# A two-block graph attention kernel on one core: in the first block's heads, seven instead of six of ten tiles take their second row by an accumulating DMA, with four buffers instead of three

## The chip, the core and the metric

The kernel runs on one core of a Trainium2 chip, as one program. A core has a matrix engine (PE), a vector engine (DVE), an activation engine (ACT), GpSimd (POOL) and a sync engine (SP), each with its own instruction stream; they meet at semaphores. DMAs are issued here by SP and by POOL, and run on 16 DMA engines. The metric is the device time of the program in microseconds (us); lower is better.

## The reference

Two graph attention blocks with a residual and a layer norm after each, on 1250 nodes and 20,000 edges (self loops are added). One attention layer is

```
h = (x @ W).reshape(n, heads, out_c)
al_s = einsum('nhc,hc->nh', h, a_src)
al_d = einsum('nhc,hc->nh', h, a_dst)
e = leaky_relu(al_s[src] + al_d[dst], 0.2)
m = segment_max(e, dst, n)
ex = exp(e - m[dst])
z = segment_sum(ex, dst, n)
alpha = ex / (z[dst] + 1e-16)
out = segment_sum(h[src] * alpha[:, :, None], dst, n)
```

The first block has a layer of 8 heads of 96 features, `elu`, and a layer of one head of 768; the second block has 4 heads of 512 and again one of 768. Then `x = layernorm(x + block(x))`.

## The kernel before

**Dense attention.** The edges are turned once into a dense matrix of counts, 1250 sources by 1250 destinations. Sources are cut into ten tiles (`T` = 10) of `P` = 125, which lie on the partitions; the destinations (`N` = 1250) are the columns. For each head and each tile the kernel makes the weights of all 125 x 1250 pairs, multiplies them by the counts, and PE sums the tiles, with the head's features `h0[:, t, g, :]` as stationary operand. `h0` lies in `hreg`, 128 columns for each tile and head, of which the first 96 (`CA`) are features, column 96 is one (its product is the sum z), and the other 31 are spare; before, all 32 are set to one in `scores_0` (L1570).

**Two ways to a tile's weights.** The exponent is max(p0 + rest, p1) + low: p0 and p1 are rows over the destinations, the same on all partitions, and `al_rest` and `al_low` are one number for each source.
- *Taken* tiles: DVE makes the maximum of both rows (`sub`, L1749), with the rows in `p_b`, into one of two buffers.
- *Summed* tiles: ACT makes relu(0.8 (al_dst + al_src)) from the row `ad_b` (`relu`, L1333) into a buffer `r_slot`, and POOL issues a DMA that adds p1 to it (L496; `accum_op=ALU.add`, 610.4 KB, the row read from `p_rows` in DRAM for each of the 125 partitions, or, in head 0, from `p_b`).

In both ways ACT then takes the exponential in place (`exp`, L1345; a taken tile's waits for `sub_done`, a summed tile's for its DMA's `add_done`), and DVE multiplies it by the counts into `a32` (`mul`, L1760), for which PE waits.

**The order in a head.** It is written out by hand in `weights_of_head`, once for ACT and once for DVE; `SUMMED` lists the summed tiles, and `TAKEN_AT` says before which `mul` DVE makes which `sub`. Heads 0 to 6 sum tiles 0, 1, 2, 7, 8, 9. With three buffers, ACT writes the relus of tiles 0, 1, 2 at the start of the head, POOL adds to them (called the first burst here), and the relus of tiles 7, 8, 9 follow once the `mul` of tiles 0, 1, 2 has freed the buffers (the second burst). DVE goes through the ten `mul`s in order of the tiles, then through the row maxima for the head after next (`maxima`, L1625, ten of 1250 columns), then to the next head. Beside these, ACT and DVE finish the features of the head before (`z_out`, `elu_exp`, `elu_relu`, `elu_high`; `elu_scale`, `elu_sum`, `elu_low`). The last head sums only 7, 8, 9 and issues these three at its start.

**Rows by SP.** In each head SP loads `p_b` for the next head once every DMA of the head's summed tiles has landed (`row_of_m`, L597), the row of al_src for the maxima (L585), and `ad_b` once the head's relus are done (L578).

## Time and profile before

| | |
|---|---|
| time, median of 3 runs | 1688.58 us (1687.0 to 1690.87) |
| profiled execution: time | 1674.38 us |
| profiled execution: span | 1672.4 us |
| PE busy | 1421.2 us (85%) |
| DVE busy | 1165.8 us (70%) |
| ACT busy | 621.6 us (37%) |
| POOL busy | 123.8 us (7%) |
| mean granted clock of PE | 0.923 of full speed |

The trace comes from one execution of its own, 14 us shorter than the median of the timed ones. Times inside the trace count from the start of its span. "Busy" is the sum of an engine's instructions; matmuls are pipelined, and their ends are modelled. The heads of the first block lie between 268 and 608 us. A timeline merges alike instructions in a row (x3); its bracket gives the idle time of the engine before the first of them, and what ended it.

### The profile page before, as it was taken

Reading aid. Unit: us, or ns where it says so; the run is one execution under the profiler, and the core shown is the slowest. Engines: PE = TensorE matmul, PEld = TensorE weight load, DVE = VectorE, ACT = ScalarE, POOL = GpSimd, SP = SyncE. Lnnn points to the kernel's source line nnn. Section 1 sums busy time; section 2 is a strip of 40 time slices with the busy share of each in tenths; the row PEclk is TensorE's granted clock in tenths of the full one; section 3 lists DMA queues with packets and bytes.
Section 4 is the critical chain, followed back from the end, with each engine's and each line's share of the span. In section 5 each row is a group of like instructions: output and inputs, shape, how many; then the busy total and the mean of one; then the engine's idle time right before and its main releaser. Section 6 shows DMA issues by size and latency. Waiting matters only on the chain.

```text
span 1672.4 us, 21239 instructions
## 1 busy us (share of the span) xinstructions
PE 1421.2 (85%) x7734; PEld 976.1 (58%) x7734; DVE 1165.8 (70%) x1764; ACT 621.6 (37%) x772; POOL 123.8 (7%) x199
## 2 busy tenths in 40 slices
PE   5889972787877889699999988899897899998897
PEld 3567662444444468578767544455453458886686
DVE  7788858899999748797347466866767531115974
ACT  3245433577666621161114334534535330000510
POOL 6000000111111100000001000100000010000010
PEclk9999995887888979789899999999998999999899
DMA  3135404788887835114333328267255272110042
GB/s 100 39 111 182 157 2 91 153 171 174 166 177 158 177 97 166 56 29 133 99 103 95 92 75 131 91 113 113 88 87 78 58 175 103 65 44 22 1 120 74
DMA packets 104222, 174.06 MB, mean 104 GB/s; under 512 B 55057, under 2 KB 72265, under 8 KB 101640
## 3 DMA queue, kind: packets, MB, share of 16 engines
q1 hardware_dynamic: 86952, 86.33, 22.3%
q0 software_dynamic: 17184, 86.55, 21.2%
q8 instruction: 58, 0.95, 0.2%
q14 instruction: 28, 0.23, 0.0%
HBM read 130.60 MB, written 38.50 MB: 101 GB/s over the span
## 4 chain that ended last, share of the span: by engine, by line
PE 52%; DVE 23%; DMA 10%; issue 7%; ACT 6%; DVEq 1%; POOL 1%; ACTq 0%; SPq 0%; POOLq 0%
PE PS L775 15%; PE PS L985 10%; PE PS L1070 8%; PE PS L778 7%; DVE ring L1625 5%; PE PS L816 4%; DMA pool_buf<-p_rows 4%; DVE ring L1685 3%; DVE areg L1760 3%; DVE ring L1675 3%; DMA h1s<-hl_out 3%; PE PS L854 2%; DMA pool_buf<-p_b 2%; PE PS L883 2%; DVE areg L1691 1%
## 5 line engine op out<-in xcount | busy, mean ns | idle before, releaser
L1070 PE MATMUL PS<-areg,hreg 125*128 125x375 f16 (+1 forms) x1440 | 270.0, 346 | 13.6 <-DVE pool_buf L1712 9.3
L985 PE MATMUL PS<-hreg,areg 125*125 125x385 f16 (+1 forms) x1200 | 209.8, 335 | 14.3 <-ACT areg L1244 13.0
L1070 PEld LDWEIGHTS PS<-areg,hreg 125*128 125x128 f16 x1440 | 140.6, 99 | 136.3 <-issue 13.4
L883 PE MATMUL PS<-areg,hreg 125*128 125x375 f32 (+1 forms) x480 | 192.1, 558 | 24.7 <-DVE areg L1760 24.6
L985 PEld LDWEIGHTS PS<-hreg,areg 125*125 125x125 f16 x1200 | 166.4, 140 | 56.3 <-issue 13.3
L883 PEld LDWEIGHTS PS<-areg,hreg 125*128 125x128 f32 x480 | 95.7, 206 | 116.8 <-issue 62.4
L1813 DVE CUSTOM_DVE_ANT_0 pool_buf<-PS,pool_buf 125x768 bf16<-125x768 f32 x40 | 36.7, 955 | 134.4 <-ACT hreg L1398 116.8
L775 PE MATMUL PS<-pool_buf 128*125 128x512 f16 x360 | 116.0, 392 | 16.0 <-DVE hreg L1888 15.3
L816 PE MATMUL PS<-areg 128*125 x528 | 109.2, 349 | 17.6 <-issue 10.2
L1237 ACT ACTIVATE ring<-ring,al_low 125x1250 f32<-125x1250 f32 x60 | 80.3, 1338 | 104.4 <-DVE ring L1675 104.1
L1549 DVE TENSOR_SCALAR areg<-areg,p_b 128x1250 f16 x176 | 96.1, 589 | 26.6 <-PE PS L816 17.4
L775 PE MATMUL PS<-areg,ring 128*125 128x384 f16 (+1 forms) x520 | 112.0, 333 | 2.2 <-DMA ring<-h1s 2.2
L816 PEld LDWEIGHTS PS<-areg 128*125 x528 | 71.2, 136 | 54.5 <-issue 38.6
L1625 DVE CUSTOM_DVE_ANT_0 ring<-pool_buf,nomask 125x1250 bf16<-125x1250 f32 x70 | 97.3, 1452 | 0.0
L1398 ACT ACTIVATE hreg<-PS 125x768 f16<-125x768 f32 x20 | 16.2, 811 | 218.0 <-PE PS L775 218.0
L1675 DVE SCALAR_TENSOR_TENSOR ring<-p_b,al_rest 125x1250 f32<-125x1250 f32 x60 | 90.5, 1516 | 0.6
L1685 DVE SCALAR_TENSOR_TENSOR ring<-ring,counts 125x1250 f32<-125x1250 f32 x60 | 87.4, 1456 | 0.5
L775 PE MATMUL PS<-areg,pool_buf 128*125 128x384 f16 (+1 forms) x360 | 87.6, 343 | 0.0
L1691 DVE TENSOR_TENSOR areg<-ring,areg 125x1250 f16<-125x1250 f32 x60 | 87.1, 1456 | 0.0
L1345 ACT ACTIVATE pool_buf<-pool_buf,al_low 125x1250 f32<-125x1250 f32 x45 | 59.8, 1332 | 70.1 <-DMA pool_buf<-p_rows 49.7
L1244 ACT ACTIVATE areg<-ring 125x1250 f16<-125x1250 f32 x60 | 74.7, 1245 | 21.1 <-DVE ring L1685 11.5
L775 PEld LDWEIGHTS PS<-areg,ring 128*125 128x125 f16 (+1 forms) x520 | 72.3, 139 | 17.1 <-DMA ring<-h1s 2.6
(204 smaller groups left out, 2260.1 us busy)
## 6 DMA issues: line engine op xcount, KB each, us to landing
pool_buf<-p_rows POOLq DMA_DIRECT2D x39, 610.4 KB, 11.0
pool_buf<-x1t POOLq DMA_DIRECT2D x38, 375.0 KB, 3.4
p_b<-p_rows SPq DMA_DIRECT2D x10, 1250.0 KB, 6.4
hreg<-in_L_gnn_W SPq DMA_DIRECT2D x48, 256.0 KB, 4.9
h1s<-hl_out SPq DMA_DIRECT2D x28, 312.5 KB, 7.7
ring<-h1s POOLq DMA_DIRECT2D x10, 875.0 KB, 4.7
pool_buf<-in_L_gnn_W SPq DMA_DIRECT2D x32, 192.0 KB, 6.0
w2b_s<-pool_buf SPq DMA_DIRECT2D x32, 192.0 KB, 6.7
```

What stands on the lines that cost most here:

```text
L775: last = nc.tensor.matmul(o, lhs(k, l), rhs(k, 0, c, w), start=k == 0 and l == 0, stop=k == chunks - 1 and l == 1)
L778: last = nc.tensor.matmul(o, lhs(k, 0), rhs(k, 1, c, w), start=False, stop=False)
L816: last = nc.tensor.matmul(PS[0:P, q, 0:w], oh_dst[:, slot * GRP + k, :], oh_src[:, slot * GRP + k, c:c + w], start=False, stop=False)
L883: last = nc.tensor.matmul(PS[:, bank + q, 0:w], h0[0:P, t, g, :], a32[0:P, t, c:c + w], start=t == 0, stop=t == T - 1)
L985: last = nc.tensor.matmul(PS[0:P, b + i, 0:w], ahl[0:P, la, t, d * P:(d + 1) * P], hl2[0:P, lh, t, c:c + w], start=begin and la + lh == 0, ...
L1070: last = nc.tensor.matmul(PS[:, bank + q, 0:w], lhs, ahl[0:P, l, t, c:c + w], start=t == 0 and i == 0, stop=t == T - 1 and i == len(terms) ...
L1237: nc.scalar.activation(ring[0:P, j % 2, :], ring[0:P, j % 2, :], ACT.Exp, bias=al_low[0:P, g % 2, t:t + 1]).then_inc(exp_done, 1)
L1549: nc.vector.tensor_scalar(oh_src[:, slot * GRP + k, :], node_iota, edge_cols[:, bass.ds(g * GRP + k, 1)], None, ALU.is_equal)
L1625: nc.vector.tensor_tensor_reduce(out=junk_[0:P, junk_free(), 0:end - c], in0=row[0:P, c:end], in1=nomask[0:P, t, c:end], scale=1.0, scalar ...
L1675: nc.vector.scalar_tensor_tensor(out=ring[0:P, j % 2, :], in0=p_b[0:P, 0, :], scalar=al_rest[0:P, g % 2, t:t + 1], in1=p_b[0:P, 1, :], op0 ...
L1685: nc.vector.scalar_tensor_tensor(out=to, in0=ring[0:P, j % 2, :], scalar=1.0, in1=counts[0:P, t, :], op0=ALU.min, op1=ALU.mult).then_inc(m ...
L1691: nc.vector.tensor_tensor(ahl[0:P, 1, t, :], ring[0:P, 2 + j % 2, :], ahl[0:P, 0, t, :], ALU.subtract).then_inc(lo_done, 1)
```

## The change

Heads 0 to 6 sum tiles 0, 1, 2, 3, 7, 8, 9, so tile 3 goes from DVE's `sub` to ACT's `relu` and a DMA; the last head sums 6 as well. That makes eight `sub`s fewer, eight relus and eight DMAs more. There are four buffers (`R` = 4): the three of before and `ring[:, 0]`, which a taken tile used. In its place the taken tiles' first buffer is now the spare columns of `h0`: 50 runs of 25 columns, 128 apart. So the memset of L1570 sets only column 96, and the matmuls take 97 instead of 128 columns of the stationary operand. ACT writes four relus at the start of a head; the other three keep their order, but one `exp` later. A relu now waits for the `mul` four summed tiles back.

```diff
-        r_slot = [pool_buf[:, at:at + N] for at in range(2 * F + N, 2 * F + 4 * N, N)]
+        r_slot = [pool_buf[:, at:at + N] for at in range(2 * F + N, 2 * F + 4 * N, N)] + [ring[:, 0, :]]
+        R = len(r_slot)
+        s_slot = [(hreg[:, :].rearrange("p (r c) -> p r c", c=128)[0:P, 0:50, CA + 1:CA + 26],
+                   lambda ap: ap.rearrange("p (r c) -> p r c", c=25)),
+                  (ring[0:P, 1, :], lambda ap: ap)]
...
-        SUMMED = [[0, 1, 2, 7, 8, 9]] * (HA - 1) + [[7, 8, 9]]
+        SUMMED = [[0, 1, 2, 3, 7, 8, 9]] * (HA - 1) + [[6, 7, 8, 9]]
+        SUM_OF = [(g, t) for g in range(HA) for t in SUMMED[g]]
         TAKEN = [[t for t in range(T) if t not in tiles] for tiles in SUMMED]
-        TAKEN_AT = [{0: (3,), 2: (4,), 4: (5,), 5: (6,)}] * (HA - 1) + [{0: (0, 1), 1: (2,), 2: (3,), 3: (4,), 4: (5,), 5: (6,)}]
+        TAKEN_AT = [{0: (4,), 2: (5,), 5: (6,)}] * (HA - 1) + [{0: (0, 1), 1: (2,), 2: (3,), 3: (4,), 4: (5,)}]
...
-                        last = nc.tensor.matmul(PS[:, bank + q, 0:w], h0[0:P, t, g, :], a32[0:P, t, c:c + w],
+                        last = nc.tensor.matmul(PS[0:CA + 1, bank + q, 0:w], h0[0:P, t, g, 0:CA + 1], a32[0:P, t, c:c + w],
...
-                    if r >= 3:
-                        act.wait_ge(mul_done, g * T + SUMMED[g][r - 3] + 1)
-                    elif g >= 1:
-                        act.wait_ge(mul_done, (g - 1) * T + SUMMED[g - 1][r + 3] + 1)
+                    if n >= R:
+                        before, tile = SUM_OF[n - R]
+                        act.wait_ge(mul_done, before * T + tile + 1)
...
-                for r in range(3):
+                for r in range(R):
                     relu(r)
...
                 exp(3)
-                relu(3)
+                exp(4)
                 relu(4)
-                exp(4)
                 relu(5)
+                exp(5)
+                relu(6)
                 if g >= 1:
                     elu_exp(g - 1, CA, g - 1, 2)
                     elu_relu(g - 1, CA, g - 1, 2)
-                for t in range(5, 8):
+                for t in range(6, 8):
                     exp(t)
...
-                nc.vector.memset(h0[:, t, :, CA:128], 1.0)
+                nc.vector.memset(h0[:, t, :, CA:CA + 1], 1.0)
```

ACT's stream in head 1, before, from the exponential of the third tile to the last relu (`pool_buf<-pool_buf,al_low` is the exponential of a summed tile, `ring<-ring,al_low` that of a taken one, `al_rest` marks a relu):

```order
L1345 ACTIVATE pool_buf<-pool_buf,al_low 125x1250 [waits add_done2]
L1264 ACTIVATE zb<-PS 96x375 [waits zp_done]
L1228 ACTIVATE row_out<-PS 20x125 [waits m_stored,mt_done]
L1345 ACTIVATE ring<-ring,al_low 125x1250 [waits sub_done]
L1333 ACTIVATE pool_buf<-pool_buf,al_rest 125x1250 [waits mul_done] x2
L1345 ACTIVATE ring<-ring,al_low 125x1250 [waits sub_done]
L1333 ACTIVATE pool_buf<-pool_buf,al_rest 125x1250 [waits mul_done]
```

The same stretch after the change (lines moved by 4 or 5; `hreg` holds a taken tile, and `ring<-pool_buf,al_rest` is a relu into the fourth buffer):

```order
L1349 ACTIVATE pool_buf<-pool_buf,al_low 125x1250 [waits add_done1]
L1269 ACTIVATE zb<-PS 96x375 [waits zp_done]
L1233 ACTIVATE row_out<-PS 20x125 [waits m_stored,mt_done]
L1349 ACTIVATE pool_buf<-pool_buf,al_low 125x1250 [waits add_done2]
L1349 ACTIVATE hreg<-hreg,al_low 125x50x25 [waits sub_done]
L1337 ACTIVATE ring<-pool_buf,al_rest 125x1250 [waits mul_done]
L1337 ACTIVATE pool_buf<-pool_buf,al_rest 125x1250 [waits mul_done]
L1349 ACTIVATE ring<-ring,al_low 125x1250 [waits sub_done]
L1337 ACTIVATE pool_buf<-pool_buf,al_rest 125x1250 [waits mul_done]
```

The instruction behind `row_out` now waits for a DMA instead of DVE, and two exponentials instead of one stand ahead of the first of the later relus.

DVE's stream in the same head, before, from the first `sub` to the last:

```order
L1749 SCALAR_TENSOR_TENSOR ring<-p_b,al_rest 125x1250 [waits mul_done,pb_in]
L1760 SCALAR_TENSOR_TENSOR areg<-pool_buf,counts 125x1250 [waits a_used,exp_done] x2
L1749 SCALAR_TENSOR_TENSOR ring<-p_b,al_rest 125x1250 [waits mul_done]
L1760 SCALAR_TENSOR_TENSOR areg<-pool_buf,counts 125x1250 [waits a_used,exp_done]
L1712 TENSOR_TENSOR ring<-PS,zb 96x500 [waits zb_done]
L1712 TENSOR_TENSOR ring<-PS,zb 96x375 x2
L1760 SCALAR_TENSOR_TENSOR areg<-ring,counts 125x1250 [waits a_used,exp_done]
L1749 SCALAR_TENSOR_TENSOR ring<-p_b,al_rest 125x1250 [waits mul_done]
L1760 SCALAR_TENSOR_TENSOR areg<-ring,counts 125x1250 [waits a_used,exp_done]
L1749 SCALAR_TENSOR_TENSOR ring<-p_b,al_rest 125x1250 [waits mul_done]
```

And after:

```order
L1755 SCALAR_TENSOR_TENSOR hreg<-p_b,al_rest 125x50x25 [waits mul_done,pb_in]
L1766 SCALAR_TENSOR_TENSOR areg<-ring,counts 125x1250 [waits a_used,exp_done]
L1766 SCALAR_TENSOR_TENSOR areg<-pool_buf,counts 125x1250 [waits a_used,exp_done]
L1755 SCALAR_TENSOR_TENSOR ring<-p_b,al_rest 125x1250 [waits mul_done]
L1766 SCALAR_TENSOR_TENSOR areg<-pool_buf,counts 125x1250 [waits a_used,exp_done]
L1717 TENSOR_TENSOR ring<-PS,zb 96x500 [waits zb_done]
L1717 TENSOR_TENSOR ring<-PS,zb 96x375 x2
L1766 SCALAR_TENSOR_TENSOR areg<-pool_buf,counts 125x1250 [waits a_used,exp_done]
L1766 SCALAR_TENSOR_TENSOR areg<-hreg,counts 125x1250 [waits a_used,exp_done]
L1755 SCALAR_TENSOR_TENSOR hreg<-p_b,al_rest 125x50x25 [waits mul_done]
```

Of four `sub`s three are left; the first and the third write the spare columns, and the `mul` of tile 3 (the one behind L1717) reads a summed tile.

## Rows read from the trace of the kernel before

**Rows 1.** Windows of heads 5, 6: length; busy PE, PEld, DVE, ACT, POOL; clock; DMA share; GB/s.

```profile
469.00:509.20 40.20, 30.68 (x94) 17.57 (x94) 39.00 (x50) 27.47 (x28) 4.99 (x6) 0.83 0.82 170
509.20:548.70 39.50, 29.72 (x92) 16.96 (x91) 38.99 (x49) 27.27 (x27) 5.00 (x6) 0.83 0.79 156
```

**Rows 2.** Timeline of DVE in head 6.

```profile
509.20 1.46 DVE L1760 SCALAR_TENSOR_TENSOR areg<-pool_buf,counts 125x1250 f32<-125x1250 f32 x1 [0.73 <-ACT pool_buf L1345]
...
525.71 1.52 DVE L1749 SCALAR_TENSOR_TENSOR ring<-p_b,al_rest 125x1250 f32<-125x1250 f32 x1
527.14 2.83 DVE L1760 SCALAR_TENSOR_TENSOR areg<-pool_buf,counts 125x1250 f32<-125x1250 f32 x2
...
548.69 1.46 DVE L1760 SCALAR_TENSOR_TENSOR areg<-pool_buf,counts 125x1250 f32<-125x1250 f32 x1 [0.23 <-ACT pool_buf L1345]
```

**Rows 3.** Timeline of ACT in head 6: start, length, operation, idle before it.

```profile
507.83 1.34 ACT L1345 ACTIVATE pool_buf<-pool_buf,al_low 125x1250 f32<-125x1250 f32 x1 [1.78 <-DMA pool_buf<-p_rows]
509.07 3.78 ACT L1333 ACTIVATE pool_buf<-pool_buf,al_rest 125x1250 f32<-125x1250 f32 x3
...
521.21 1.34 ACT L1345 ACTIVATE pool_buf<-pool_buf,al_low 125x1250 f32<-125x1250 f32 x1 [6.50 <-DMA pool_buf<-p_rows]
...
525.15 1.34 ACT L1345 ACTIVATE pool_buf<-pool_buf,al_low 125x1250 f32<-125x1250 f32 x1 [2.00 <-DMA pool_buf<-p_rows]
...
528.00 1.34 ACT L1345 ACTIVATE pool_buf<-pool_buf,al_low 125x1250 f32<-125x1250 f32 x1 [1.15 <-DMA pool_buf<-p_rows]
...
529.77 1.32 ACT L1345 ACTIVATE ring<-ring,al_low 125x1250 f32<-125x1250 f32 x1
531.00 2.55 ACT L1333 ACTIVATE pool_buf<-pool_buf,al_rest 125x1250 f32<-125x1250 f32 x2
...
547.32 1.34 ACT L1345 ACTIVATE pool_buf<-pool_buf,al_low 125x1250 f32<-125x1250 f32 x1 [1.76 <-DMA pool_buf<-p_rows]
```

**Rows 4.** Timeline of POOL: the DMA that opens the second burst, heads 0, 1, 5, 6.

```profile
291.82 0.82 POOL L496 DMA_DIRECT2D pool_buf<-p_b  x1 [17.57 <-ACT pool_buf L1333]
...
333.30 0.83 POOL L496 DMA_DIRECT2D pool_buf<-p_rows  x1 [16.28 <-ACT pool_buf L1333]
...
492.43 0.83 POOL L496 DMA_DIRECT2D pool_buf<-p_rows  x1 [18.45 <-ACT pool_buf L1333]
...
532.61 0.83 POOL L496 DMA_DIRECT2D pool_buf<-p_rows  x1 [18.63 <-ACT pool_buf L1333]
```

**Rows 5.** Windows of the two DMA bursts of head 6 and the gap between.

```profile
509.00:526.40 17.40, 9.04 (x36) 6.11 (x34) 17.03 (x31) 8.61 (x11) 2.51 (x3) 0.76 1.05 202
526.40:534.50 8.10, 7.59 (x19) 4.40 (x20) 8.10 (x9) 6.95 (x9) 1.49 (x2) 0.67 0.04 8
534.50:546.40 11.90, 10.99 (x31) 5.47 (x30) 11.83 (x9) 10.53 (x9) 1.00 (x2) 1.00 0.99 209
```

**Rows 6.** Timeline of SP: loads of the next rows, ends of heads 0, 5, 6.

```profile
310.92 0.32 SPq L597 DMA_DIRECT2D p_b<-p_rows  x1
...
490.05 0.34 SPq L585 DMA_DIRECT2D pool_buf<-as_rows  x1
...
547.38 0.34 SPq L597 DMA_DIRECT2D p_b<-p_rows  x1
```

**Rows 7.** Timeline of ACT in heads 0 and 1.

```profile
287.58 1.34 ACT L1345 ACTIVATE pool_buf<-pool_buf,al_low 125x1250 f32<-125x1250 f32 x1 [1.87 <-DMA pool_buf<-p_b]
...
327.65 1.34 ACT L1345 ACTIVATE pool_buf<-pool_buf,al_low 125x1250 f32<-125x1250 f32 x1 [0.59 <-DMA pool_buf<-p_rows]
...
330.30 1.34 ACT L1345 ACTIVATE ring<-ring,al_low 125x1250 f32<-125x1250 f32 x1 [0.73 <-DVE ring L1749]
```

**Rows 8.** Timeline of PE in the last head.

```profile
563.85 6.57 PE L883 MATMUL PS<-areg,hreg 125*128 125x500 f32 x18
```

**Rows 9.** Instructions of line 1570: duration ns min/median/max, first and last start.

```profile
L1570 DVE MEMSET hreg<- x10: 272/272/272, 85.0 to 232.3; 128x256 f32 x10
```

**Rows 10.** Groups of DVE before 245 us, by form: busy, mean ns, idle before.

```profile
L1573 DVE TENSOR_TENSOR ring<-hreg,pool_buf 125x768 f32<-125x768 f32 x20 | 18.6, 930 | 6.5 <-ACT hreg L1306 6.1
```

More of the change, by code:

```diff
@@ L245, in gnn_kernel @@
         relu_done = sem("relu_done")
-        add_done = [sem(f"add_done{i}") for i in range(3)]
+        add_done = [sem(f"add_done{i}") for i in range(R)]
         exp_done = sem("exp_done")
@@ L364, in added @@
         def added(eng, g):
-            for i in range(3):
-                eng.wait_ge(add_done[i], 16 * (relus(g) // 3))
+            for i in range(R):
+                eng.wait_ge(add_done[i], 16 * len(range(i, relus(g), R)))
         EARLY, LATER = [(0, 500), (500, 500)], [(1000, 250)]
@@ L495, in _ @@
                     pool.wait_ge(relu_done, n + 1)
-                    pool.dma_start(r_slot[n % 3][0:P], p_rows[g, 1].partition_broadcast(P) if g else p_b[0:P, 1, :], accum_op=ALU.add).then_inc(add_done[n % 3], 16)
+                    pool.dma_start(r_slot[n % R][0:P], p_rows[g, 1].partition_broadcast(P) if g else p_b[0:P, 1, :], accum_op=ALU.add).then_inc(add_done[n % R], 16)
             arows(1, arow, as2_0.rearrange("h c -> (h c)"), ad2_0.rearrange("h c -> (h c)"), (arow_used, 1))
@@ L1328, in relu @@
                         act.wait_ge(ad_in, 16 * (g + 1))
-                    if r >= 3:
-                        act.wait_ge(mul_done, g * T + SUMMED[g][r - 3] + 1)
-                    elif g >= 1:
-                        act.wait_ge(mul_done, (g - 1) * T + SUMMED[g - 1][r + 3] + 1)
-                    nc.scalar.activation(r_slot[n % 3][0:P], ad_b[0:P], ACT.Relu, scale=1 - SLOPE,
+                    if n >= R:
+                        before, tile = SUM_OF[n - R]
+                        act.wait_ge(mul_done, before * T + tile + 1)
+                    nc.scalar.activation(r_slot[n % R][0:P], ad_b[0:P], ACT.Relu, scale=1 - SLOPE,
                                          bias=al_rest[0:P, g % 2, t:t + 1]).then_inc(relu_done, 1)
@@ L1338, in exp @@
                         n = relus(g) + SUMMED[g].index(t)
-                        x_ = r_slot[n % 3][0:P]
-                        act.wait_ge(add_done[n % 3], 16 * (n // 3 + 1))
+                        x_ = r_slot[n % R][0:P]
+                        act.wait_ge(add_done[n % R], 16 * (n // R + 1))
                     else:
                         n = TAKEN[g].index(t)
-                        x_ = ring[0:P, n % 2, :]
+                        x_ = s_slot[n % 2][0]
                         act.wait_ge(sub_done, subs(g) + n + 1)
                     nc.scalar.activation(x_, x_, ACT.Exp, bias=al_low[0:P, g % 2, t:t + 1]).then_inc(exp_done, 1)
-                for r in range(3):
+                for r in range(R):
                     relu(r)
@@ L1748, in sub @@
                         dve.wait_ge(mul_done, g * T)
-                    nc.vector.scalar_tensor_tensor(out=ring[0:P, n % 2, :], in0=p_b[0:P, 0, :],
-                                                   scalar=al_rest[0:P, g % 2, t:t + 1], in1=p_b[0:P, 1, :],
+                    to, shaped = s_slot[n % 2]
+                    nc.vector.scalar_tensor_tensor(out=to, in0=shaped(p_b[0:P, 0, :]),
+                                                   scalar=al_rest[0:P, g % 2, t:t + 1], in1=shaped(p_b[0:P, 1, :]),
                                                    op0=ALU.add, op1=ALU.max).then_inc(sub_done, 1)
@@ L1756, in mul @@
                     if t in SUMMED[g]:
-                        e = r_slot[(relus(g) + SUMMED[g].index(t)) % 3][0:P]
+                        e, shaped = r_slot[(relus(g) + SUMMED[g].index(t)) % R][0:P], lambda ap: ap
                     else:
-                        e = ring[0:P, TAKEN[g].index(t) % 2, :]
-                    nc.vector.scalar_tensor_tensor(out=a32[0:P, t, :], in0=e, scalar=1.0, in1=counts[0:P, t, :],
+                        e, shaped = s_slot[TAKEN[g].index(t) % 2]
+                    nc.vector.scalar_tensor_tensor(out=shaped(a32[0:P, t, :]), in0=e, scalar=1.0,
+                                                   in1=shaped(counts[0:P, t, :]),
                                                    op0=ALU.min, op1=ALU.mult).then_inc(mul_done, 1)
```

## The prediction

> **What bounds the kernel now.** The change sits in the eight heads of the first block, so I read that stage first, by windows of one head each. In heads 5 and 6 DVE is busy 39.00 of 40.20 and 38.99 of 39.50 us [rows 1]. The reader is to see that DVE has no room there; and the page's share of 70% for DVE, a mean over all stages, would hide it. That alone would make each `sub` taken from DVE a gain. So the second question is whether anything else is as long as a head. DVE's timeline says yes: the last `mul` of heads 5 and 6 comes after 0.73 and 0.23 us of idle time that ACT's exponential of a summed tile ended [rows 2], and that exponential was itself held by a DMA, for 1.78 and 1.76 us [rows 3].
>
> Following that DMA back gives a loop that never passes through DVE's queue. In head 6 [rows 3, 4]: at 507.83 the last exponential of head 5 starts, its DMA having just landed; three relus follow from 509.07; their three DMAs (the first burst) are ready at 521.21, 525.15 and 528.00; then ACT does the third tile's exponential, two small evacuations, tile 3's exponential (529.77) and the first later relu (531.00), and POOL issues the second burst from 532.61; its last DMA is ready at 547.32, where the next turn starts. That is 39.5 us. The windows of the 16 DMA engines show what fills it [rows 5]: a DMA share of 1.05 from 509.0 to 526.4 (the two rows of `p_b`, the stores of features and three accumulating DMAs), 0.04 from 526.4 to 534.5, and 0.99 from 534.5 to 546.4. So inside a burst the DMA engines are full, and between bursts they wait for ACT. SP's load of the next `p_b`, which waits until a head's last DMA has landed, is issued at 310.92 for head 0 and at 547.38 for head 6 [rows 6]: six turns in 236.5 us, 39.4 each. DVE's work of 39.0 us and this loop of 39.4 us are level, and the loop is a little the longer.
>
> **The change part by part.** All sums are made against the profiled execution (1674.4 us); the median of the timed runs lies 14.2 us higher, and I carry the difference over unchanged.
>
> *The `sub`s.* Eight fewer; each holds DVE 1.43 us from its start to the start of the next instruction (525.71 to 527.14 [rows 2]). In heads 0 to 6 that shortens DVE's part of a turn from 39.0 to 37.6 us. It is worth nothing while the DMA loop is longer; the whole 10.0 us (7 x 1.43) if that cover were gone.
>
> *The fourth DMA of the first burst.* It queues behind three others on engines that are already full, and in a burst one lands every (528.00 - 521.21) / 2 = 3.4 us in head 6 [rows 3], 2.85 at the least and 3.94 at the most. I take 3.3 us; the bounds are 2.85 and 3.94.
>
> The Trainium skill's page "DMA: Bandwidth & Descriptors", section "Anatomy of one DMA — SWDGE (gpsimd) path", gives a DMA about 2.0 us plus its bytes over 436 GB/s; for 125 x 1250 floats (625,000 bytes) the part that would queue is an estimated 1.4 us. The landings of this trace, 2.85 to 3.94 us apart, do not agree with it for an accumulating DMA. By it the fourth would be hidden behind ACT's small evacuations, and the sum would be that of the second rival below, +5 instead of +16.
>
> *The wait that comes with it.* ACT works in order. Its exponential of tile 3 waited for a `sub` that DVE had made long before; now it waits for the fourth DMA, and behind it in ACT's queue stand the relus that open the second burst. So the queueing lands in the loop. From the third landing to the issue of the second burst took 532.61 - 528.00 = 4.61 us [rows 3, 4]. After the change it is the fourth landing, then two exponentials and one relu (1.24 us each, as 529.77 to 531.00), then POOL's 0.37 us: 4.09. So the interval changes by +3.3 + 4.09 - 4.61 = +2.8 us.
>
> *The second burst* keeps its three DMAs. It took 14.7 us from issue to landing in head 6, where no row for the maxima is loaded, and 507.83 - 492.43 = 15.4 in head 5, where SP issued that load at 490.05, just ahead [rows 3, 4, 6]. After the change the load still follows the small evacuation, but the burst comes 2.8 us later, so part of these 0.7 us of overlap should go: I take 0.3 off, bounds 0 and 0.7. Heads 2 to 6 each: +2.5 us, together +12.5.
>
> *Head 1* now loses 333.30 - 327.65 = 5.65 us between landing and issue, because ACT waits 0.73 us for DVE's `sub` of tile 3 [rows 4, 7]; the change replaces that wait: 3.3 + 4.09 - 5.65 = +1.7. *Head 0* has 291.82 - 287.58 = 4.24 us there: 3.3 + 4.09 - 4.24 = +3.1.
>
> *The last head.* Its four DMAs are issued early and used late, from tile 6 on. PE is what the end of this head runs on (18 matmuls without a break from 563.85 to 570.42 [rows 8], DVE's `sub`s beside them), so the missing `sub` gives 0; bounds 0 and -1.4.
>
> *The memsets* take 0.272 us each, ten times [rows 9], and now write 8 instead of 256 columns: at most 2.7 us less on DVE in the counting stage, where DVE and PE take turns. I take -1.0; bounds 0 and -2.7.
>
> *The spare columns.* Runs of 25 are not in the trace. The nearest row reads runs of 96 of the same tensor: 768 elements in 0.93 us [rows 10], 1.21 ns each, against 1.46 us for 1250 contiguous ones [rows 2], 1.17 ns each. I take no extra cost; DVE and ACT would have slack for some, since both then wait for the loop. The upper bound is a rival.
>
> *Fewer stationary columns* touch PE alone, which waits for DVE's `mul` through heads 0 to 6: 0.
>
> Sum: 12.5 + 1.7 + 3.1 - 1.0 = +16.3 us, so 1690.7 for a profiled execution, and **1705 us** for the median. Differences under about 0.2% (3.4 us) cannot be told from no change.
>
> **The rivals.**
> *Faster: DVE is the bound.* If a turn of the DMA loop could shrink below DVE's 37.6 us, the gain would be 7 x 1.43 = 10.0 us and up to 2.7 of memsets: about 1677. For it speaks DVE's 39 of 39.5 us. Against it: the loop has to lose 1.8 us, and the change gives it one DMA more and no shorter step than the 0.5 us between landing and issue. It decides from the point where the fourth DMA lands before the third does now.
> *The fourth DMA is hidden.* If it lands within 1.77 us of the third (528.00 to 529.77, when ACT comes to tile 3), nothing waits for it, but ACT still does one exponential more ahead of the relu: 1.77 + 3 x 1.24 + 0.37 = 5.86 instead of 4.61, +1.25 less 0.3, in heads 2 to 6; +0.2 in head 1; and about +1.3 in head 0; with the memsets +5, 1694. Against it the spacing of 2.85 or more.
> *No change*: the same, with the second burst's 0.7 us and the memsets' 2.7 us all given back: +1 to +3.
> *Strided access at half speed.* Two `sub`s and two `mul`s of a head would take 5.6 us more on DVE: 37.6 + 5.6 = 43.2, 1.3 above the forecast's 41.9; some 9 us more over heads 0 to 6, and in the last head three tiles of a `sub`, an exponential and a `mul` with nothing to hide them, 4 us each: near 1725. The runs of 96 speak against it.
>
> **How the numbers follow.** Forecast 0.74; hidden DMA 0.10; strided cost 0.05; DVE bound 0.06; no change 0.05. So faster 0.06, same 0.05, slower 0.89. The upper end is the forecast with 3.94 us a landing, no relief and no gain from memsets: 5 x 3.4 + 2.4 + 3.8 = +23, 1712. The lower end is the hidden DMA, 1694; with the landings at 2.85 us and all reliefs the forecast itself gives +9, 1698.
>
> **What would show it.** Right: turns of 41 to 43 us between SP's loads of `p_b`; DVE idle 3 to 5 us a head ahead of its later `mul`s; ACT's exponential of tile 3 waiting for a DMA some 3 us after the exponential of tile 2; first relu of the second burst about 4 us behind the fourth landing. Wrong: turns near 38 us with DVE still full, or a fourth landing less than 2 us behind the third. Instructions on the spare columns well above 1.5 us would be the strided rival.

## The result and the profile after

| | before | after |
|---|---|---|
| time, median of 4 runs each | 1687.79 us (1683.29 to 1690.87) | 1702.41 us (1699.42 to 1706.53) |
| ratio | | 1.0093, 95% interval 1.0069 to 1.0117 |
| profiled execution: time, span | 1674.38, 1672.4 us | 1699.42, 1697.6 us |
| DVE, ACT, POOL busy | 1165.8, 621.6, 123.8 us | 1152.5, 629.2, 130.0 us |

The change makes the kernel slower by 14.6 us; 16.3 were forecast, and the time lies in the range. DVE has 13 us less to do, and the kernel is longer all the same.

SP's loads of `p_b` at the ends of heads 0, 5 and 6 answer to [rows 6]:

```profile
312.57 0.32 SPq L602 DMA_DIRECT2D p_b<-p_rows  x1
...
521.39 0.32 SPq L602 DMA_DIRECT2D p_b<-p_rows  x1
...
563.66 0.34 SPq L602 DMA_DIRECT2D p_b<-p_rows  x1
```

Six turns from 312.57 to 563.66 are 251.1 us, 41.85 each, where they were 39.4. Turn by turn (heads 1 to 6) the difference is +1.32, +2.08, +2.68, +3.15, +2.63 and +2.77 us.

ACT in head 5 (start, length, operation, idle before it), which answers to [rows 3]:

```profile
492.46 1.34 ACT L1349 ACTIVATE ring<-ring,al_low 125x1250 f32<-125x1250 f32 x1 [5.95 <-DMA ring<-p_rows]
...
495.67 1.34 ACT L1349 ACTIVATE pool_buf<-pool_buf,al_low 125x1250 f32<-125x1250 f32 x1 [1.26 <-DMA pool_buf<-p_rows]
...
498.63 1.34 ACT L1349 ACTIVATE pool_buf<-pool_buf,al_low 125x1250 f32<-125x1250 f32 x1 [1.26 <-DMA pool_buf<-p_rows]
...
501.64 1.34 ACT L1349 ACTIVATE pool_buf<-pool_buf,al_low 125x1250 f32<-125x1250 f32 x1 [1.16 <-DMA pool_buf<-p_rows]
502.88 1.33 ACT L1349 ACTIVATE hreg<-hreg,al_low 125x1250 f32<-125x1250 f32 x1
504.12 1.32 ACT L1337 ACTIVATE ring<-pool_buf,al_rest 125x1250 f32<-125x1250 f32 x1
```

The three landings at 492.46, 495.67 and 498.63 look as they did before. What is new is 501.64: tile 3's exponential waits for a fourth landing, 3.01 us behind the third. Behind it stands the exponential of tile 4 (`hreg`, the strided buffer), and only then, at 504.12, the first of the later relus. POOL's issues of the two bursts, which answer to [rows 4]:

```profile
481.74 0.83 POOL L501 DMA_DIRECT2D ring<-p_rows  x1 [14.22 <-ACT ring L1337]
...
505.73 0.83 POOL L501 DMA_DIRECT2D ring<-p_rows  x1 [19.71 <-ACT ring L1337]
...
524.30 0.84 POOL L501 DMA_DIRECT2D pool_buf<-p_rows  x1 [14.06 <-ACT pool_buf L1337]
```

From the third landing to the second burst's issue 505.73 - 498.63 = 7.10 us pass, where 4.61 passed before. From the first burst's issue to the second's it is 505.73 - 481.74 = 23.99. The windows of the 16 DMA engines in head 6, cut at the same points as [rows 5], show the same thing as a longer first stretch (the share is the last column but one):

```profile
522.50:543.05 20.55, 10.64 (x42) 7.08 (x40) 20.29 (x33) 11.63 (x14) 3.33 (x4) 0.71 1.05 201
543.05:550.65 7.60, 7.60 (x21) 3.50 (x20) 7.56 (x9) 6.41 (x7) 1.51 (x2) 0.90 0.17 20
550.65:562.60 11.95, 9.98 (x29) 4.24 (x27) 8.75 (x7) 9.07 (x8) 0.99 (x2) 1.00 0.97 202
```

The engines are full until the fourth DMA is through (1.05, for 20.55 instead of 17.40 us), mostly idle while ACT works through its queue (0.17, for 7.60 instead of 8.10 us), and full again (0.97, for 11.95 instead of 11.90 us). In heads 2 to 5 SP's row for the maxima runs in that gap too (issued at 500.84 in head 5), so it is less empty there. DVE no longer bounds these heads. Windows of heads 5 and 6, and then DVE's timeline in head 5, answering to [rows 1] and [rows 2]:

```profile
480.10:522.60 42.50, 31.25 (x91) 16.93 (x91) 37.49 (x48) 28.31 (x28) 5.83 (x7) 0.80 0.88 175
522.60:565.00 42.40, 29.51 (x92) 15.45 (x91) 37.62 (x48) 28.45 (x28) 5.83 (x7) 0.84 0.82 158
```

```profile
519.38 1.46 DVE L1766 SCALAR_TENSOR_TENSOR areg<-pool_buf,counts 125x1250 f32<-125x1250 f32 x1 [2.06 <-issue]
522.59 1.46 DVE L1766 SCALAR_TENSOR_TENSOR areg<-pool_buf,counts 125x1250 f32<-125x1250 f32 x1 [1.75 <-ACT pool_buf L1349]
```

DVE is busy 37.49 of 42.50 us, 1.5 less than before, and idle for 5.0. Ahead of its last two `mul`s of the head it stands 2.06 and 1.75 us (the first is put down to "issue", but it begins just behind the end, at 519.29, of the exponential that ACT began at 517.95, after 2.54 us of waiting for a DMA).

The last `mul` of the last head starts at 600.53; before, it started at 584.21:

```profile
600.53 1.46 DVE L1766 SCALAR_TENSOR_TENSOR areg<-pool_buf,counts 125x1250 f32<-125x1250 f32 x1 [2.63 <-ACT pool_buf L1349]
```

So the loss at the end of the heads is 16.3 us in these two executions. The profiled executions end 25 us apart, since what runs behind the last head, whose code is the same, also takes 8.9 us longer in this one. e8 below is the same kernel profiled once more: its last `mul` starts at 601.01, 16.8 us later than before, and behind it, it is 1.1 us shorter than before. So those 9 us are not the change; the medians of the timed runs differ by 14.6.

### The profile page after: what moved, and what is told of

The parts are those of the page before. It is cut to its first block, busy times and chain, and to the rows that moved or that the text cites. A ratio compares the mean times of both kernels' runs of the same rounds, so it can differ in the third digit from the quotient of the medians.

```text
span 1697.6 us, 21257 instructions
## 1 busy us (share of the span) xinstructions
PE 1426.8 (84%) x7734; PEld 966.3 (57%) x7734; DVE 1152.5 (68%) x1756; ACT 629.2 (37%) x780; POOL 130.0 (8%) x207
## 4 chain that ended last, share of the span: by engine, by line
PE 50%; DMA 18%; DVE 16%; ACT 9%; issue 6%; DVEq 1%; POOL 1%; ACTq 0%; SPq 0%; POOLq 0%
PE PS L780 14%; PE PS L990 10%; DMA pool_buf<-p_rows 8%; PE PS L783 7%; PE PS L1075 6%; DMA h1s<-hl_out 5%; PE PS L821 4%; DVE ring L1690 3%; DVE ring L1680 3%; ACT pool_buf L1337 2%; PE PS L859 2%; DMA ring<-p_rows 2%; DVE ring L1630 2%; DVE areg L1696 1%; PE PS L888 1%
## 5 line engine op out<-in xcount | busy, mean ns | idle before, releaser
L888 PE MATMUL PS<-areg,hreg 125*97 125x375 f32 (+1 forms) x480 | 191.2, 554 | 35.6 <-DVE areg L1766 35.6
L990 PEld LDWEIGHTS PS<-hreg,areg 125*125 125x125 f16 x1200 | 166.9, 140 | 56.2 <-issue 13.3
L888 PEld LDWEIGHTS PS<-areg,hreg 125*97 125x97 f32 x480 | 81.6, 176 | 140.4 <-issue 97.7
L780 PE MATMUL PS<-pool_buf 128*125 128x512 f16 x360 | 118.3, 399 | 14.6 <-DVE hreg L1895 14.0
L821 PEld LDWEIGHTS PS<-areg 128*125 x528 | 71.0, 136 | 52.6 <-issue 36.3
L1349 ACT ACTIVATE pool_buf<-pool_buf,al_low 125x1250 f32<-125x1250 f32 x40 | 53.4, 1334 | 79.2 <-DMA pool_buf<-p_rows 57.0
## 6 DMA issues: line engine op xcount, KB each, us to landing
ring<-p_rows POOLq DMA_DIRECT2D x12, 610.4 KB, 11.2
```

The source lines that it names most:

```text
L780: last = nc.tensor.matmul(o, lhs(k, l), rhs(k, 0, c, w), start=k == 0 and l == 0, stop=k == chunks - 1 and l == 1)
L821: last = nc.tensor.matmul(PS[0:P, q, 0:w], oh_dst[:, slot * GRP + k, :], oh_src[:, slot * GRP + k, c:c + w], start=False, stop=False)
L888: last = nc.tensor.matmul(PS[0:CA + 1, bank + q, 0:w], h0[0:P, t, g, 0:CA + 1], a32[0:P, t, c:c + w], start=t == 0, stop=t == T - 1)
L990: last = nc.tensor.matmul(PS[0:P, b + i, 0:w], ahl[0:P, la, t, d * P:(d + 1) * P], hl2[0:P, lh, t, c:c + w], start=begin and la + lh == 0, ...
```

## The experiments

My theory: the loss is ACT's order, not DMA capacity. The fourth DMA of the first burst lands 3 us behind the third, ACT waits for it with the relus of the second burst queued behind, and one more exponential stands between. Rivals: the 16 DMA engines have no room for a seventh DMA wherever it is waited for; the strided buffer is slow; DVE bounds.

Each ratio is to before, timed beside it on the same chip; the chips differ between some of the lines. "Turn" is the mean of six between SP's loads of `p_b` at the ends of heads 0 and 6, in the profiled execution.

| kernel | ratio to before, 95% interval | loads | turn, us |
|---|---|---|---|
| before | | 310.92, 547.38 | 39.41 |
| changed kernel (e8) | 1.0104 (1.0075 to 1.0133) | 313.59, 564.12 | 41.76 |
| e1: relus early | 0.9970 (0.9953 to 0.9986) | 308.68, 543.87 | 39.20 |
| e2: tile 6 for 3 | 1.0010 (0.9994 to 1.0026) | 310.39, 548.64 | 39.71 |
| e3: spare columns alone | 0.9997 (0.9983 to 1.0011) | 310.90, 547.81 | 39.48 |
| e4: tile 6, relus earliest | 1.0024 (1.0005 to 1.0044) | 310.00, 549.80 | 39.97 |
| e5: before, relus early | 0.9977 (0.9960 to 0.9994) | 309.85, 543.83 | 39.00 |
| e6: tile 6, relus early | 0.9980 (0.9962 to 0.9998) | 310.31, 544.86 | 39.09 |
| e7: half the fourth DMA | 1.0054 (1.0033 to 1.0074) | 312.34, 556.22 | 40.65 |
| e9: e1, half the fourth DMA | 0.9959 (0.9948 to 0.9971) | 308.89, 539.13 | 38.37 |
| e10: one exponential later | 1.0041 (1.0025 to 1.0058) | 311.70, 555.30 | 40.60 |
| e11: e1, half the row for the maxima | 0.9950 (0.9932 to 0.9969) | 308.21, 539.61 | 38.57 |
| e12: e1, that row later | 1.0019 (1.0002 to 1.0037) | 309.43, 546.97 | 39.59 |

**e1: the later relus ahead of the wait.** Against the changed kernel, in ACT's stream:

```diff
-                exp(3)
-                exp(4)
                 relu(4)
                 relu(5)
-                exp(5)
+                exp(3)
                 relu(6)
+                exp(4)
+                exp(5)
```

> The changed kernel, with the first two relus of the second burst moved ahead of the exponential of tile 3 in heads 0 to 6, the third behind it; everything else, the seven DMAs of a head included, stays. My theory (the fourth DMA is in the loop because ACT, in order, waits for it ahead of the relus that open the second burst): the burst is issued some 3.9 us earlier, while the fourth DMA still runs, the last landing comes about 3 us earlier, turns fall from 41.9 to about 39 us, and most of the loss is gone: 1682 to 1688 us. Rival, the sixteen DMA engines as such (a seventh DMA costs its 3.3 us wherever it is issued): 1698 to 1704. Rival, the access to the spare columns or ACT's one relu more: 1698 to 1704.

Measured: 1670.63 us, before 1676.96 on that chip. The whole loss is gone, and 0.3% more. ACT in head 5:

```profile
486.19 1.34 ACT L1349 ACTIVATE pool_buf<-pool_buf,al_low 125x1250 f32<-125x1250 f32 x1 [1.39 <-DMA pool_buf<-p_rows]
...
487.94 1.32 ACT L1337 ACTIVATE ring<-pool_buf,al_rest 125x1250 f32<-125x1250 f32 x1
...
490.40 1.32 ACT L1349 ACTIVATE pool_buf<-pool_buf,al_low 125x1250 f32<-125x1250 f32 x1
...
506.10 1.34 ACT L1349 ACTIVATE pool_buf<-pool_buf,al_low 125x1250 f32<-125x1250 f32 x1 [1.50 <-DMA pool_buf<-p_rows]
```

The relu (487.94) now follows the third landing by 1.75 us instead of 5.49, and the exponential of tile 3 (490.40) waits for nothing: ACT comes to it late enough. The same seven DMAs run, so their number is not what made the changed kernel slow.

The turns leave out the last head, and in this trace that head is longer. From the load of `p_b` to its last `mul` it takes 584.87 - 543.87 = 41.0 us, where it took 36.8 before and 36.9 after the change. Eighteen matmuls that took 6.57 us before [rows 8] take 9.51, ACT's next evacuation waits for them, and PE's granted clock there is at its lower level (0.50; before, 0.90 at the same distance from the load):

```profile
558.00:563.00 5.00, 5.00 (x15) 3.13 (x14) 4.96 (x4) 1.99 (x2) 0.00 (x0) 0.50 1.05 211
```

```profile
561.57 9.51 PE L888 MATMUL PS<-areg,hreg 125*97 125x500 f32 x18
```

```profile
572.01 0.58 ACT L1269 ACTIVATE zb<-PS 96x500 f32<-96x500 f32 x1 [5.39 <-PE PS L920]
```

The traces of e4, e11 and e12 show the same: a clock of 0.50 there and a last head of 41.7, 39.6 and 39.5 us. In the traces of the other eight kernels of the table it is 36.3 to 37.4 us. What keeps the clock down is open, and whether the timed executions share it is not shown.

**e2: tile 6 summed in the place of tile 3.** It too makes seven DMAs, four of them in the first burst, but tile 6 is used late:

```diff
-        SUMMED = [[0, 1, 2, 3, 7, 8, 9]] * (HA - 1) + [[6, 7, 8, 9]]
+        SUMMED = [[0, 1, 2, 6, 7, 8, 9]] * (HA - 1) + [[6, 7, 8, 9]]
```

with ACT's order of before (tile 3, two relus, tile 4, relu, tile 5), and with DVE's `sub`s of tiles 3, 4 and 5 placed to match; the lines for both are left out here.

> The changed kernel, with tile 6 instead of tile 3 summed in heads 0 to 6 (so DVE makes tiles 3, 4 and 5), ACT's order as in the kernel before: exponential of tile 3, two relus, exponential of tile 4, third relu. The same seven DMAs, the same first burst of four, the same three subs, but the exponential behind the third landing waits for no DMA. My theory: the interval from third landing to second burst is 4.6 us again, the fourth DMA runs in the gap between the bursts, turns are 39.4 to 40.2 us: 1684 to 1692. Rival, the DMA engines as such: 1698 to 1704. Rival, DVE as the bound: a sub less, 1676 to 1679.

Measured: 1.0010. ACT in head 5:

```profile
489.31 1.34 ACT L1349 ACTIVATE pool_buf<-pool_buf,al_low 125x1250 f32<-125x1250 f32 x1 [1.16 <-DMA pool_buf<-p_rows]
...
491.07 1.33 ACT L1349 ACTIVATE hreg<-hreg,al_low 125x1250 f32<-125x1250 f32 x1
492.31 1.32 ACT L1337 ACTIVATE ring<-pool_buf,al_rest 125x1250 f32<-125x1250 f32 x1
```

From the third landing (489.31) through tile 3 to the relu (492.31) it is 3.00 us, as in [rows 3] (528.00 to 531.00). The fourth DMA is there, and nothing in the loop waits for it. What the seventh DMA costs by itself is then some 0.3 us a turn at most, this turn's distance from that of before.

**e3: the spare columns alone.** The kernel before, with the strided buffer, the short memset and 97 stationary columns; `SUMMED`, the three buffers and the order are those of before. One place of the edit:

```diff
-                    e = ring[0:P, TAKEN[g].index(t) % 2, :]
+                    e, shaped = s_slot[TAKEN[g].index(t) % 2]
```

> The kernel before with only the spare columns taken into use: taken tiles alternate between 50 runs of 25 columns and a contiguous buffer, 97 stationary columns, the short memset; six summed tiles, three buffers and ACT's order as before. My theory: the heads unchanged, 0.4 us from the memsets: 1684 to 1689, strided instructions no longer than 1.55 us. Rival, strided access costs: DVE's turn grows from 39.0 by up to 5.6 us, 1690 to 1725.

Measured: 0.9997. Groups of DVE in the heads, `hreg` strided and `ring` contiguous (x count, busy, mean ns):

```profile
L1754 DVE SCALAR_TENSOR_TENSOR hreg<-p_b,al_rest 125x1250 f32<-125x1250 f32 x18 | 27.3, 1519 | 4.0 <-DMA p_b<-p_rows 3.6
L1765 DVE SCALAR_TENSOR_TENSOR areg<-hreg,counts 125x1250 f32<-125x1250 f32 x18 | 26.2, 1454 | 0.1
L1754 DVE SCALAR_TENSOR_TENSOR ring<-p_b,al_rest 125x1250 f32<-125x1250 f32 x17 | 25.8, 1518 | 0.3
L1765 DVE SCALAR_TENSOR_TENSOR areg<-ring,counts 125x1250 f32<-125x1250 f32 x17 | 24.7, 1454 | 0.0
```

1519 against 1518 ns for a `sub`, 1454 against 1454 for a `mul`: runs of 25 cost nothing, and the rival falls.

**e4: tile 6, with the relus as early as they go.** The first stands right behind the third exponential, ahead of two evacuations (against the changed kernel; `SUMMED` and the `sub`s as in e2).

```diff
                     exp(t)
+                    if t == 2:
+                        relu(4)
                     if g >= 1:
                         z_out(g - 1, CA, [t])
+                relu(5)
                 m_out(g + 1)
                 exp(3)
+                relu(6)
                 exp(4)
-                relu(4)
-                relu(5)
                 exp(5)
-                relu(6)
```

> Tile 6 instead of tile 3, and ACT's later relus as early as their buffers come free: the first behind the exponential of tile 2, the second behind the small evacuations, the third behind the exponential of tile 3. My theory: the second burst is issued about 3 us behind the third landing instead of 7.4 as in the changed kernel, its DMAs queue behind the fourth without a gap, a turn is 38 to 39 us, near DVE's 37.6: 1676 to 1685. Rival, the DMA engines as such: 1698 to 1704.

Measured: 1.0024, a miss. SP in head 4: the load of the row for the maxima, and the load of `p_b` that waits for the last DMA:

```profile
455.87 1.89 SPq L590 DMA_DIRECT2D pool_buf<-as_rows  x1
...
472.75 0.32 SPq L602 DMA_DIRECT2D p_b<-p_rows  x1
```

The row's load, which here comes after the second burst has begun (454.05), takes 1.89 us to issue instead of 0.34 before, and the burst's last DMA, issued at 458.26, lands only by 472.75, 14.5 us later. In head 6, where no such row is loaded, that interval is 11.2. e6, e11 and e12 follow this up.

**e5: the kernel before with its later relus early.** How much of e1's gain is the order alone?

```diff
-                exp(3)
                 relu(3)
                 relu(4)
-                exp(4)
+                exp(3)
                 relu(5)
+                exp(4)
```

> The kernel before (six summed tiles, three buffers), with only ACT's order changed: the first two relus of the second burst stand ahead of the exponential of tile 3, the third one exponential later. It asks how much of what the earlier relus gave with seven tiles is due to the order alone. My theory: the DMA loop (39.4 us a turn) loses one exponential, 1.24 us, and falls to 38.2, below DVE's 39.0, so DVE bounds the turn: 0.4 us a turn, 2 to 3 us in all (ratio 0.998 to 0.999). A first rival: the order alone gives all of the 5 us that the seven-tile kernel with early relus is ahead of before, so that the seventh tile is worth nothing. A second: DVE, which has no room here, waits for the later exponential of tile 3, and the time is that of before or up to 5 us more.

Measured: 0.9977. Windows of heads 5 and 6:

```profile
465.50:504.50 39.00, 30.21 (x91) 17.34 (x91) 38.72 (x49) 27.63 (x27) 5.00 (x6) 0.82 0.85 175
504.50:543.80 39.30, 29.97 (x93) 17.16 (x92) 39.02 (x49) 27.39 (x27) 5.00 (x6) 0.83 0.83 157
```

DVE is busy 38.72 of 39.00 and 39.02 of 39.30 us. So with six tiles the order takes the 0.4 us a turn that the loop was longer, and then DVE is the bound, as the theory had it. By time e1 (0.9970) and e5 (0.9977) cannot be told apart: the seventh tile is worth nothing measurable even where it does no harm.

**e6: tile 6, with e1's place for the relus** (two behind `m_out`, ahead of tile 3); the diff is against e2.

```diff
                 m_out(g + 1)
-                exp(3)
                 relu(4)
                 relu(5)
-                exp(4)
+                exp(3)
                 relu(6)
+                exp(4)
                 exp(5)
```

> Seven summed tiles with tile 6 in the place of tile 3, and the relus of the second burst where the fast tile-3 kernel has them: two right behind the row_out evacuation, ahead of the exponential of tile 3, then tile 3, the third relu, tiles 4 and 5. The earlier try put the first relu one evacuation further ahead, where in head 1 it waited 2.55 us for a mul of DVE, and gained nothing (ratio 1.0024). If that place was the cause, this kernel is as fast as the tile-3 kernel with early relus: ratio 0.995 to 0.999. If the cause is that tile 6's DMA and the second burst overlap, or that the exponential of tile 5 waits for a sub made late and holds those behind it, it stays at 1.001 to 1.004.

Measured: 0.9980, so tile 6 is no obstacle and e4's place for the relus was. The reason named in the expectation is not the right one, though: in head 1 the relu waits 2.26 us for DVE here too. What differs is that SP issues the row for the maxima ahead of the second burst again (450.09, burst at 451.25 in head 4), since `row_out`, which releases it, is ahead of the relus.

**e7: the fourth DMA halved**, in the changed kernel; the second half of tile 3's sum is left out.

```diff
+                    w = N // 2 if g < HA - 1 and SUM_OF[n][1] == 3 else N
-                    pool.dma_start(r_slot[n % R][0:P], p_rows[g, 1].partition_broadcast(P) if g else p_b[0:P, 1, :], accum_op=ALU.add).then_inc(add_done[n % R], 16)
+                    pool.dma_start(r_slot[n % R][0:P, 0:w], p_rows[g, 1, 0:w].partition_broadcast(P) if g else p_b[0:P, 1, 0:w], accum_op=ALU.add).then_inc(add_done[n % R], 16)
```

> The changed kernel, in which the DMA of tile 3 in heads 0 to 6 adds only to the first 625 of 1250 columns; the other half of the sum is left out. A dose test of the term that I put at 3.3 us a head. If the fourth DMA's landing is set by its bytes on full engines, it comes 1.5 us behind the third instead of 3.0, and six turns and head 0 lose 1.5 us each less, down to the point where ACT reaches tile 3 by itself (1.77 us behind the third landing): 8 to 10 us less than the changed kernel, ratio to before 1.003 to 1.005. If what it costs is a fixed time of one more DMA, the landing stays 2.5 to 3 us behind and the time within 3 us of the changed kernel's.

Measured: 1.0054, 5.1 us below the changed kernel beside it, less than the 8 to 10 expected. ACT in head 5:

```profile
494.37 1.34 ACT L1350 ACTIVATE pool_buf<-pool_buf,al_low 125x1250 f32<-125x1250 f32 x1 [1.38 <-DMA pool_buf<-p_rows]
...
496.13 1.32 ACT L1350 ACTIVATE pool_buf<-pool_buf,al_low 125x1250 f32<-125x1250 f32 x1
497.36 1.33 ACT L1350 ACTIVATE hreg<-hreg,al_low 125x1250 f32<-125x1250 f32 x1
498.59 1.32 ACT L1338 ACTIVATE ring<-pool_buf,al_rest 125x1250 f32<-125x1250 f32 x1
```

Tile 3's exponential (496.13) follows 1.76 us behind the third landing and waits for nothing. So the wait is gone with half the bytes, and a turn is 40.65 us, 1.1 less than in e8. What is left above before, 1.24 a turn in the mean (0.5 to 2.1 from head to head), has the size of one exponential, the second one (497.36) ahead of the relu: in this head the relu follows the third landing by 4.22 instead of 3.00 us. That is the prediction's "hidden DMA" case.

**e8: the changed kernel once more**, beside e5 to e7, with no edit.

> The changed kernel itself, once more, beside the three others on one chip, so that their distances to it come from the same runs. Expected: 13 to 18 us above before, ratio 1.007 to 1.011.

Measured: 1.0104, 14.5 us above before, with turns of 41.76.

**e9: e1 with the fourth DMA halved**, e7's edit in e1.

> Seven summed tiles with the relus of the second burst ahead of the exponential of tile 3 (the fast seven-tile kernel), in which the DMA of tile 3 in heads 0 to 6 adds only to the first 625 of 1250 columns; the other half of the sum is left out. The seven-tile kernel with early relus turns in 39.2 us, DVE busy 37.5 of them, and is no faster than the six-tile kernel with early relus, where DVE is full at 39.0. My theory: with seven tiles the DMAs bound the turn even when no relu stands behind the fourth, so 1.5 us less on the DMA engines shows: turns of 37.6 (DVE) to 38.2, 6 to 10 us less than with the whole DMA, ratio to before 0.991 to 0.994. The rival: ACT's and DVE's order sets the 39.2, and the DMA's bytes do not matter: ratio 0.996 to 0.999.

Measured: 0.9959; turns of 38.37, 0.83 below e1's. The direction is the theory's, the size about half: by time e9 is only some 2 us ahead of e1, within the intervals.

**e10: the additional exponential alone removed** from between the relus, in the changed kernel.

```diff
                 exp(3)
-                exp(4)
                 relu(4)
                 relu(5)
-                exp(5)
+                exp(4)
                 relu(6)
+                exp(5)
```

> The changed kernel with the exponential of tile 4 put back behind the first two of the later relus, as its place was before: tile 3, relu, relu, tile 4, relu, tile 5. The wait for the fourth DMA stays ahead of the relus; only the additional exponential between them goes. By my sum this takes 1.24 us off each of seven heads: turns of 40.6, 7 to 9 us below the changed kernel, ratio to before 1.004 to 1.006. If the wait for the fourth landing is the whole loss, the time stays at the changed kernel's, 1.008 to 1.011; if the additional exponential is the whole of it, the time is that of before, 0.998 to 1.001.

Measured: 1.0041; turns of 40.60, as worked out. ACT in head 5:

```profile
493.11 1.34 ACT L1349 ACTIVATE pool_buf<-pool_buf,al_low 125x1250 f32<-125x1250 f32 x1 [1.41 <-DMA pool_buf<-p_rows]
...
496.06 1.34 ACT L1349 ACTIVATE pool_buf<-pool_buf,al_low 125x1250 f32<-125x1250 f32 x1 [1.09 <-DMA pool_buf<-p_rows]
497.30 1.32 ACT L1337 ACTIVATE ring<-pool_buf,al_rest 125x1250 f32<-125x1250 f32 x1
...
499.75 1.33 ACT L1349 ACTIVATE hreg<-hreg,al_low 125x1250 f32<-125x1250 f32 x1
```

The wait for the fourth landing stays (496.06, 2.95 us behind the third); the relu follows after one exponential. With e7 and e2 this makes a square: both steps 41.8 us a turn, the wait alone 40.6, the exponential alone 40.65, neither 39.7. (e1 is no corner of it: it puts even the one exponential of before behind the relus.) Each step is worth 0.9 to 1.2 us, together 2.05 of the 2.35 us that a turn of e8 is longer than before; the other 0.3 us are e2's distance from before.

**e11 and e12: the row for the maxima, in e1.** In e1 the turns of heads 2 to 5 average 40.0 us and head 6 takes 37.6. Windows of heads 5 and 6 of e1:

```profile
465.70:506.30 40.60, 28.89 (x90) 15.02 (x89) 37.55 (x47) 28.39 (x28) 5.83 (x7) 0.83 0.93 183
506.30:543.90 37.60, 28.30 (x87) 15.19 (x88) 36.19 (x47) 28.21 (x28) 5.83 (x7) 0.82 0.90 181
```

In head 6 a turn is shorter than DVE's 39.0 us of work before. In head 5 DVE has 3 us of room, and the DMA share is 0.93. POOL's issue of the second burst's last DMA in these heads, and SP's loads:

```profile
493.24 0.83 POOL L501 DMA_DIRECT2D pool_buf<-p_rows  x1 [1.62 <-ACT pool_buf L1337]
...
532.71 0.84 POOL L501 DMA_DIRECT2D pool_buf<-p_rows  x1 [1.88 <-ACT pool_buf L1337]
```

```profile
488.40 0.38 SPq L590 DMA_DIRECT2D pool_buf<-as_rows  x1
...
506.28 0.32 SPq L602 DMA_DIRECT2D p_b<-p_rows  x1
...
543.87 0.34 SPq L602 DMA_DIRECT2D p_b<-p_rows  x1
```

From that issue to the load of `p_b` it is 506.28 - 493.24 = 13.04 us in head 5 and 543.87 - 532.71 = 11.16 in head 6. e11 loads half of the row for heads 2 to 7 and leaves the other half of the maxima's input as it was; e12 moves the load behind SP's other one:

```diff
+                w = N // 2 if 2 <= g < HA else N
-                sp.dma_start(as_0[:, :] if g < HA else as_b, as_rows[g].partition_broadcast(128)).then_inc(asb_in, 16)
+                sp.dma_start(as_0[:, 0:w] if g < HA else as_b, as_rows[g, 0:w].partition_broadcast(128)).then_inc(asb_in, 16)
```

```diff
+                load_ad(g)
                 if g + 1 < HA:
                     load_as(g + 1)
-                load_ad(g)
```

> Seven summed tiles with the relus of the second burst early, in which SP's load of the row for the maxima brings only the first half of the row for heads 2 to 7 (the other half of the maxima's input is left as it was). In the kernel with early relus the turns of heads 2 to 5 average 40.0 us, while head 6, in which no such row is loaded, turns in 37.6; and from the issue of the second burst's last DMA to its landing 12.8 to 13.8 us pass in heads 3 to 5, 11.2 in head 6. Theory: with seven tiles the DMA engines bound a turn, and this load, which goes out some 5 us ahead of that DMA, is on the path. Half of it gives 1.0 to 1.5 us back in each of heads 2 to 5, 4 to 6 us in all: ratio 0.993 to 0.995. The rival: heads 2 to 5 are longer for another reason (DVE's and ACT's small steps on the head before), and the ratio stays at 0.996 to 0.998.

> The same kernel, whole, with SP's load of the row for the maxima moved behind its load of the other row, so that it is issued at the second burst's last DMA and lands behind it, outside the loop of tiles 7 to 9. If that load is what lengthens the turns of heads 2 to 5, they fall towards 37.6 us, 4 to 8 us less in all: ratio 0.992 to 0.995, the fastest kernel of the study. If the load then holds up the maxima on DVE, or the next load of the two rows and the first burst behind it, the time only moves there: ratio 0.996 to 1.000.

Measured: e11 0.9950, turns of 38.57 (heads 2 to 5 average 38.8, 1.2 less than in e1, as expected, but head 6 is 1.2 longer; by time the intervals of e11 and e1 overlap); e12 1.0019, above both of its expected ranges. In e12 POOL issues the last DMA of heads 5 and 6, and SP the row (in head 5 alone) and `p_b`:

```profile
495.93 0.83 POOL L501 DMA_DIRECT2D pool_buf<-p_rows  x1 [1.62 <-ACT pool_buf L1337]
...
535.72 0.84 POOL L501 DMA_DIRECT2D pool_buf<-p_rows  x1 [1.63 <-ACT pool_buf L1337]
```

```profile
496.04 0.48 SPq L590 DMA_DIRECT2D pool_buf<-as_rows  x1
509.24 0.32 SPq L602 DMA_DIRECT2D p_b<-p_rows  x1
...
546.97 0.34 SPq L602 DMA_DIRECT2D p_b<-p_rows  x1
```

The row goes out 0.11 us after the last DMA and yet that DMA is done only 13.3 us after its issue (head 6, without a row: 11.25). Here a load issued behind an accumulating DMA, from another engine's queue, is not served behind it; it takes from it. The Trainium skill's page "DMA: Bandwidth & Descriptors", section "Queues, rings and completion order", says that each DMA engine goes round among the queues it has work for; this trace agrees, with 13.3 against 11.25 us. So e1's turn is set at least in part by the DMA engines (e9, e11), the row for the maxima is part of that, and moving it within the second burst does not help. That e4's whole loss is this row was not tested by itself.

## Why the prediction was right

**The loop, not DVE, bounds the kernel:** right. DVE had 1.5 us a head less to do and stood idle for 5.0 (busy 37.49 of 42.50). e5 shows how level the two were: 0.4 us off the loop, and DVE is full at 39.0.

**The fourth DMA, +3.3 us:** right in kind, a little large. The fourth landing is 3.01 us behind the third in head 5, and 3.05 to 3.10 in heads 0, 1 and 6. The Trainium skill's page "DMA: Bandwidth & Descriptors", section "Anatomy of one DMA — SWDGE (gpsimd) path", from which I had estimated 1.4 us, does not fit an accumulating DMA in this case.

**Fourth landing to issue, 4.09 us:** 505.73 - 501.64 = 4.09. (The prediction's list of signs gives these 4 us to the first relu; it starts 2.48 us behind the landing, and its DMA is issued at 4.09.) The net is 7.10 - 4.61 = +2.49 where I had +2.8, and +2.54 in the mean of heads 2 to 6 between the issues of the two bursts. e10 and e7 show its two parts, the exponential (41.76 - 40.60 = 1.16 us by turns, 1.24 by its row) and the wait (41.76 - 40.65 = 1.1).

**Relief of the second burst, -0.3 us:** did not come. From the burst's issue to the load of `p_b` heads 2 to 6 took 15.16 us in the mean before and 15.36 after; in head 5 it is 521.39 - 505.73 = 15.66. So a turn grew by 2.66 us in the mean, where I had 2.5: two sizes were off and nearly cancel.

**Heads 1 and 0, +1.7 and +3.1:** +1.32 and +2.05 (the first relu of head 0 starts at 268.43 before and 268.03 after, and the load of `p_b` at its end 1.65 us later). In head 0 the interval from third landing to issue did grow by 2.9; but the third landing came 0.6 us sooner behind the first relu, and the second burst took 0.3 us less.

**The memsets, -1.0:** the ten are shorter, 65 instead of 272 ns [rows 9]:

```profile
L1575 DVE MEMSET hreg<- 128x8 f32 x10 | 0.7, 65 | 0.2 <-DVE al L1582 0.2
```

That is 2.1 us less on DVE; the heads start 0.4 us earlier. But in e8, the same kernel, they start 1.1 us later than before, and in e3, with the same short memsets, 0.2 us later: no run shows that the memsets gave anything. **The last head, 0:** right; the load ahead of it comes 16.28 us later, its last `mul` 16.32. The sum of what was measured, 2.05 + 1.32 + 13.31 - 0.4 = 16.3, is the shift of the last `mul` and, by luck in part, the forecast's sum. In e8 the same terms are 1.57 + 2.25 + 11.82 + 1.1 = 16.7: the sum comes again, its terms scatter by up to 1.5 us.

**The rivals:** strided access costs nothing (e3). The hidden DMA is what e7 made: +1.24 us a turn, where +1.25 less 0.3 of relief had been worked out; the relief did not come there either, and by time it is +9 us (1.0054) where that rival had +5. DVE as the bound holds only once the relus stand ahead of the wait, and then for six tiles (e5), not for seven, where the DMA engines come first (e9, e11).

## What to carry to other kernels

On an engine that works in order, an instruction that opens the next batch of transfers must not stand behind one that waits for the last of the current batch. When a unit of work is moved from a full engine to DMA, look at what its wait is placed ahead of, before its bytes: the same seven transfers gave +1.0% and -0.3%, by the order of six instructions. And when two limits are level (39.0 and 39.4 us here), relieving one is worth at most their distance.
